# First attention: equal score pieces, the causal mask added by TensorE, maxima over whole banks

**Profile.** One profiled execution on the slowest core, in us unless ns is written; L12 is line 12 of the kernel. 1 busy time (PEld: TensorE's weight loads), 2 busy tenths in 40 slices (PEclk: granted clock), 3 DMA queues, 4 the chain that ended last, 5 costly groups with the idle time before them and its releaser, 6 DMA issues. The chain is left out here.

```text
span 508.2 us, 9419 instructions; the slowest of 8 cores (497.0 to 508.2 us)
## 1 busy us (share of the span) xinstructions
PE 403.8 (79%) x3281; PEld 259.0 (51%) x3281; DVE 350.9 (69%) x1157; ACT 301.3 (59%) x579; POOL 179.0 (35%) x311
## 2 busy tenths in 40 slices
PE   0893896889989999898776567399999999996235
PEld 0483463545454454454345234287877777664013
DVE  3658596898898988977333776676666656662693
ACT  1346773898787887887311667436555655562464
POOL 7100059634836637303340043224343443211100
PEclk9955797799999999999976888889999999999656
DMA  8960166759600000000002000010000000000000
GB/s 172 355 165 1 35 102 135 72 78 247 126 2 3 3 1 2 1 1 2 1 29 86 1 1 0 6 49 1 2 2 1 1 2 1 2 0 1 1 1 31
DMA packets 65969, 21.84 MB, mean 43 GB/s; under 512 B 53939, under 2 KB 63562, under 8 KB 65922
## 3 DMA queue, kind: packets, MB, share of 16 engines
q1 hardware_dynamic: 64650, 19.77, 17.5%
q10 hardware_dynamic: 1272, 1.48, 1.3%
HBM read 17.76 MB, written 3.48 MB: 42 GB/s over the span
## 5 line engine op out<-in xcount | busy, mean ns | idle before, releaser
L1017 ACT ACTIVATE heads_e<-heads_psB 128x512 f32<-128x512 f32 (+3 forms) x160 | 85.9, 560 | 24.4 <-PE heads_psB L1188 22.7
L2022 ACT ACTIVATE attn_e<-attn_masked_scores,attn_negm 128x709 f32<-128x709 f32 (+5 forms) x96 | 58.6, 612 | 50.0 <-DVE attn_negm L2069 50.0
L2069 DVE CUSTOM_DVE_ANT_0 attn_masked_scores<-attn_psS,attn_mask 128x709 f32<-128x709 f32 (+5 forms) x96 | 49.3, 560 | 23.8 <-PE attn_psS L2156 13.9
L1188 PE MATMUL heads_psB<-heads_qT,heads_kT 98*128 98x197 bf16 (+2 forms) x320 | 56.7, 267 | 8.0 <-ACT heads_e L1017 7.9
L1069 DVE CUSTOM_DVE_ANT_0 heads_masked<-heads_psA,raw_mask 128x454 bf16<-128x454 f32 (+3 forms) x128 | 50.7, 423 | 13.9 <-PE heads_psA L1177 13.7
L1177 PE MATMUL heads_psA<-heads_kT,heads_qT 96*128 96x454 bf16 (+6 forms) x256 | 56.6, 305 | 1.5 <-ACT heads_qT L993 1.0
L1205 PE MATMUL heads_psO<-heads_e,heads_v 128*32 128x197 f32 (+5 forms) x640 | 50.1, 371 | 1.4 <-POOL heads_e L973 1.4
L1064 DVE TENSOR_REDUCE heads_mpart<-heads_psA 128x1 f32<-128x512 f32 x64 | 41.4, 651 | 3.1 <-PE heads_psA L1177 3.0
L973 POOL TENSOR_SCALAR_AFFINE_SELECT heads_e<-heads_e 128x512 f32<-128x512 f32 (+1 forms) x48 | 27.3, 607 | 40.0 <-ACT heads_e L1017 40.0
L1188 PEld LDWEIGHTS heads_psB<-heads_qT,heads_kT 98*128 98x128 bf16 x320 | 26.7, 99 | 27.1 <-ACT heads_qT L997 10.5
L1177 PEld LDWEIGHTS heads_psA<-heads_kT,heads_qT 96*128 96x128 bf16 (+1 forms) x256 | 20.0, 103 | 29.6 <-DVE heads_mpart L1064 14.1
(11 more groups left out here) (380 smaller groups left out, 972.5 us busy)
## 6 DMA issues: line engine op xcount, KB each, us to landing
front_w<-in_L_ffn_w SPq DMA_DIRECT2D x2, 1024.0 KB, 15.3
q_scratch<-qkv_o SPq DMA_DIRECT2D x6, 256.0 KB, 2.2
raw_raw<-q_scratch SPq DMA_DIRECT2D x32, 48.0 KB, 2.9
front_w<-in_L_ffn_w_gate SPq DMA_DIRECT2D x1, 1024.0 KB, 11.5
front_w<-in_L_ffn_w_up SPq DMA_DIRECT2D x1, 1024.0 KB, 15.1
front_w<-in_L_ffn_w_down SPq DMA_DIRECT2D x1, 1024.0 KB, 14.0
all_wc<-in_L_attn_Wc SPq DMA_DIRECT2D x1, 1024.0 KB, 11.3
all_wq<-in_L_attn_Wq SPq DMA_DIRECT2D x2, 512.0 KB, 12.4
```

What stands on the lines that cost most here:

```text
L1017: act.activation(e[:, s, r, B_AT[u]:B_AT[u] + B_COLS[u]], psB[:, (r + u) % 2, 0:B_COLS[u]], ACT.Exp, scale=HD ** -0.5).then_inc(s_exp, 1)
L1188: last = pe.matmul(psB[:, (r + u) % 2, at:at + cols], kT[:, s, j * P:(j + 1) * P], qT[:, r, q0:q0 + cols], start=True, stop=True)
L2022: act.activation(e[0:rows, s, hh, E_AT[j]:E_AT[j] + w], masked[0:rows, u % 4, 0:w], ACT.Exp, bias=negm[0:rows, s, u:u + 1], scale=-1.0, ac ...
L2069: dve.tensor_tensor_reduce(masked[0:rows, u % 4, 0:w], psS[0:rows, b0:b0 + w], mask[0:rows, K_AT[j]:K_AT[j] + w], -1.0, 3e38, ALU.add, ALU ...
```

**Old kernel.**

| what | value |
| --- | --- |
| median of 3 runs | 506.49 us (505.45 to 511.72) |
| span of the profiled execution (slowest core) | 508.2 us |
| first to last start of an A score matmul, that core | 83.6 to 237.2 us |
| PE busy, share of the span | 403.8 us, 79% |
| DVE busy | 350.9 us, 69% |
| ACT busy | 301.3 us, 59% |
| POOL busy | 179.0 us, 35% |
| granted TensorE clock of the cores | 0.889 to 0.900 |

**Reference program.**

```python
scores = jnp.einsum('bhqd,bhkd->bhqk', q, k) / math.sqrt(HD)
causal = jnp.tril(jnp.ones((Sx, Sx), dtype=bool))
scores = jnp.where(causal, scores, -jnp.inf)
aw = jax.nn.softmax(scores, axis=-1)
...
aw = aw[:, :, 0] - lam * aw[:, :, 1]
attn = jnp.einsum('bhqk,bhkd->bhqd', aw, v) * (1.0 - LAMBDA_INIT)
```

**Patch.** The A scores now all have 128 query rows: key columns from 70 on go in pieces of 128 columns, four or three to a unit, and the first 70 key columns of all six row tiles make the fifth unit. For the pieces on the diagonal TensorE adds the mask by a matmul of the identity with the mask, accumulated in the bank. VectorE takes one reduction per unit, which gives a maximum for each piece, and one small reduction joins up to six of them for each row tile. The place of a row tile among the maxima is given by M_ORDER. The separate masked output is gone.

```diff
-A_TILES = [[(5, 0, 512, 0)], [(4, 0, Q_AT[4], 0)], [(3, 0, Q_END[3], 0)], [(2, 0, Q_END[2], 0), (4, Q_AT[4], P, Q_END[2])],
-           [(1, 0, Q_END[1], 0), (0, 0, Q_END[0], Q_END[1]), (5, 512, LAST, Q_END[1] + Q_END[0])]]
...
+FIRST = Q_AT[1]
+M_ORDER = [3, 5, 2, 1, 4, 0]
+A_TILES = [[(4, FIRST, 4 * P, 0)], [(5, FIRST, 4 * P, 0)], [(3, FIRST, 3 * P, 0), (5, FIRST + 4 * P, P, 3 * P)],
+           [(2, FIRST, 2 * P, 0), (1, FIRST, P, 2 * P)], [(i, 0, FIRST, n * FIRST) for n, i in enumerate(M_ORDER)]]
+
+A_MASKS = [(3 * P, 1, P), None, (2 * P, 2, P), (P, 2, P), ((NT - 1) * FIRST, 1, FIRST)]
+
+A_PIECES = [(4, P), (4, P), (4, P), (3, P), (NT, FIRST)]
+A_SLOTS = [slice(4 * NT + 2, 5 * NT), slice(NT + 2, 2 * NT), slice(3, 7), slice(2 * NT + 4, 3 * NT + 1), slice(1, NT * NT, NT)]
...
-                    if n == 0:
-                        dve.wait_ge(front.s_mask, 2)
-                    for u, tile in enumerate(A_TILES):
+                    for u, (pieces, cols) in enumerate(A_PIECES):
                         dve.wait_ge(s_A, AU * n + u + 1)
-                        for i, k0, cols, at in tile:
-                            rows, bank = Q_ROWS[i], (AU * n + u) % 3
-                            scores, far = psA[0:rows, bank, at:at + cols], mpart[0:rows, s, i % 2:i % 2 + 1]
-                            if k0 + cols < Q_END[i]:
-                                last = dve.tensor_reduce(far, scores, AX.X, ALU.max, negate=True)
-                            else:
-                                end = MASK_AT + Q_END[i] - Q_AT[i]
-                                if k0:
-                                    dve.wait_ge(s_max, AU * n + FAR_UNIT[i] + 1)
-                                last = dve.tensor_tensor_reduce(masked[0:rows, M_AT[i]:M_AT[i] + cols], scores, mask[0:rows, end - cols:end], -1.0, far if k0 else 3e38,
-                                                                ALU.add, ALU.min, negm[0:rows, s, i:i + 1])
-                        last.then_inc(s_max, 1)
+                        scores = psA[:, (AU * n + u) % 3, 0:pieces * cols].rearrange("p (n c) -> p n c", c=cols)
+                        dve.tensor_reduce(mparts[:, s, A_SLOTS[u]], scores, AX.X, ALU.max, negate=True).then_inc(s_max, 1)
                         between(u)
+                    dve.wait_ge(s_max, AU * n + AU)
+                    if n >= 2:
+                        dve.wait_ge(s_mS, n - 1)
+                    dve.tensor_reduce(negm[:, s, :], mparts[:, s, :].rearrange("p (i n) -> p i n", n=NT), AX.X, ALU.min).then_inc(s_fin, 1)
...
-                        last = pe.transpose(psMb[96:98, Q_AT[c]:Q_AT[c] + rows], mS[0:rows, s, c, :], k.ident[0:rows, 0:rows])
+                        last = pe.transpose(psMb[96:98, Q_AT[c]:Q_AT[c] + rows], mS[0:rows, s, M_ORDER.index(c), :], k.ident[0:rows, 0:rows])
...
-                    for i, k0, cols, at in A_TILES[u]:
-                        rows = Q_ROWS[i]
-                        last = pe.matmul(psA[0:rows, bank, at:at + cols], qT[0:96, r, Q_AT[i]:Q_AT[i] + rows], kT[0:96, s, k0:k0 + cols],
-                                         start=True, stop=True)
+                    for m, (i, k0, cols, at) in enumerate(A_TILES[u]):
+                        last = pe.matmul(psA[:, bank, at:at + cols], qT[0:96, r, Q_AT[i]:Q_AT[i] + P], kT[0:96, s, k0:k0 + cols],
+                                         start=(m == 0), stop=A_MASKS[u] is None)
+                    if A_MASKS[u] is not None:
+                        if n == 0 and u == 0:
+                            pe.wait_ge(front.s_mask, 2)
+                        at, pieces, cols = A_MASKS[u]
+                        last = pe.matmul(psA[:, bank, at:at + pieces * cols].rearrange("p (n c) -> p n c", c=cols), k.ident[:, :],
+                                         mask[:, MASK_AT:MASK_AT + cols].unsqueeze(1).to_broadcast([P, pieces, cols]), start=False, stop=True)
                     last.then_inc(s_A, 1)
```

More of the change, by code:

```diff
@@ L703 @@
 Q_END = [min(at + rows, T) for at, rows in zip(Q_AT, Q_ROWS)]
-A_TILES = [[(5, 0, 512, 0)], [(4, 0, Q_AT[4], 0)], [(3, 0, Q_END[3], 0)], [(2, 0, Q_END[2], 0), (4, Q_AT[4], P, Q_END[2])],
-           [(1, 0, Q_END[1], 0), (0, 0, Q_END[0], Q_END[1]), (5, 512, LAST, Q_END[1] + Q_END[0])]]
-FAR_UNIT = {5: 0, 4: 1}
-M_AT = [sum(Q_END[:i]) for i in range(NT)]
+FIRST = Q_AT[1]
[5 more added lines that the diff above has]
+A_SLOTS = [slice(4 * NT + 2, 5 * NT), slice(NT + 2, 2 * NT), slice(3, 7), slice(2 * NT + 4, 3 * NT + 1), slice(1, NT * NT, NT)]
 AU = len(A_TILES)
@@ L910, in stage_heads @@
         kT = sb("kT", [ST, 2, TP], BF16)
-        mpart, negm = sb("mpart", [P, 2, 2]), sb("negm", [P, 2, NT])
+        mparts, negm = sb("mparts", [P, 2, NT * NT]), sb("negm", [P, 2, NT])
         mS = sb("mS", [P, 2, NT, 2], BF16)
-        masked = sb("masked", [P, sum(Q_END)], BF16)
         e = sb("e", [P, 2, QH, PT_COLS])
@@ L931, in stage_heads @@
         s_K, s_kT, s_Q, s_qT, s_M, s_mT = sem("k_turned"), sem("kT_ready"), sem("q_turned"), sem("qT_ready"), sem("m_turned"), sem("mT_ready")
-        s_A, s_max, s_mh, s_mS = sem("scoresA"), sem("maxed"), sem("m_high"), sem("mS_ready")
+        s_A, s_max, s_fin, s_mh, s_mS = sem("scoresA"), sem("maxed"), sem("parts_joined"), sem("m_high"), sem("mS_ready")
         s_B, s_exp, s_pv, s_oT, s_oturn, s_on = sem("scoresB"), sem("exps"), sem("pv"), sem("oT_ready"), sem("o_turned"), sem("o_read")
@@ L1029, in _ @@
                 dve.wait_ge(front.s_stored, 48 * TILES)
-                dve.memset(negm[:, :, :], 0.0).then_inc(s_initv, 1)
+                dve.memset(mparts[:, :, :], 3e38).then_inc(s_initv, 1)
                 dve.memset(oT[:, T:TP], 1.0).then_inc(s_initv, 1)
@@ L1054, in maxima @@
                 def maxima(n, s, between):
-                    if n == 0:
-                        dve.wait_ge(front.s_mask, 2)
-                    for u, tile in enumerate(A_TILES):
+                    for u, (pieces, cols) in enumerate(A_PIECES):
                         dve.wait_ge(s_A, AU * n + u + 1)
-                        for i, k0, cols, at in tile:
-                            rows, bank = Q_ROWS[i], (AU * n + u) % 3
-                            scores, far = psA[0:rows, bank, at:at + cols], mpart[0:rows, s, i % 2:i % 2 + 1]
-                            if k0 + cols < Q_END[i]:
-                                last = dve.tensor_reduce(far, scores, AX.X, ALU.max, negate=True)
-                            else:
-                                end = MASK_AT + Q_END[i] - Q_AT[i]
-                                if k0:
-                                    dve.wait_ge(s_max, AU * n + FAR_UNIT[i] + 1)
-                                last = dve.tensor_tensor_reduce(masked[0:rows, M_AT[i]:M_AT[i] + cols], scores, mask[0:rows, end - cols:end], -1.0, far if k0 else 3e38,
-                                                                ALU.add, ALU.min, negm[0:rows, s, i:i + 1])
-                        last.then_inc(s_max, 1)
+                        scores = psA[:, (AU * n + u) % 3, 0:pieces * cols].rearrange("p (n c) -> p n c", c=cols)
+                        dve.tensor_reduce(mparts[:, s, A_SLOTS[u]], scores, AX.X, ALU.max, negate=True).then_inc(s_max, 1)
                         between(u)
+                    dve.wait_ge(s_max, AU * n + AU)
+                    if n >= 2:
+                        dve.wait_ge(s_mS, n - 1)
+                    dve.tensor_reduce(negm[:, s, :], mparts[:, s, :].rearrange("p (i n) -> p i n", n=NT), AX.X, ALU.min).then_inc(s_fin, 1)
                 def negate(n, s, u):
                     if u == 0:
-                        dve.wait_ge(s_max, AU * n + AU)
+                        dve.wait_ge(s_fin, n + 1)
                         if n >= 2:
```

**Effect.** The edit cost 1.3% of the run time.

The changed kernel took 517.64 us (median of 5 runs, 514.18 to 529.83); the kernel before, run beside it on the same chip, took 511.72 us (5 runs, 505.45 to 512.47). The ratio, from undisturbed runs of both, is 1.0134 with a 95% interval of 1.0077 to 1.0191: slower by 1.3%, some 7 us. The profiled execution has a span of 512.5 us (508.2 before).

What follows compares the result with a forecast made beforehand. TensorE and ScalarE together were taken to bound most of the first attention. Of at most 0.45 us a head added to TensorE, about half should vanish, leaving +0.15 us a head, 5 us: 511 us, range 500 to 520.

Steps and rivals of the forecast that it cites:

- That TensorE and ScalarE set the pace, not VectorE: First attention: in 20 us TensorE is busy 18.69, VectorE 17.84, ScalarE 16.40 us; VectorE's gaps are waits for TensorE's late units.
- What VectorE saves: Maxima of the first attention: from 3.64 us a head to about 3.15 plus a 0.2 us join; saves 0.25 us, 8 in all.
- a freer VectorE: First attention: what a less loaded VectorE gives back, with TensorE's waits for ScalarE, should absorb about half of TensorE's added cost.
- the forecast's other half: First attention: TensorE's waits for ScalarE, with what a freer VectorE gives back, should absorb about half of TensorE's added cost.
- What TensorE pays: A scores in TensorE's queue: masks 0.3 to 0.46 us, short pieces about 0.1 us; at most 0.45 us a head, 14 us.
- its small part: A scores on TensorE: the six short pieces cost about 0.1 us a head more in weight loads.
- How much of it comes through: First attention: about half of TensorE's added cost should vanish, leaving +0.15 us a head, 5 us.
- the written sum: First attention: TensorE's at most 0.45 us a head, about half of it vanishing, put at +0.15 us a head, 5 us.
- The other side: First attention: the bank handshake with VectorE sets the pace, masks fit TensorE's gaps, 0.25 us a head come through: 498 us.
- The place in the queue: First attention: at most 0.45 us a head lands in TensorE's in-order queue, ahead of the scores that ScalarE waits for.

**Why the prediction was right, and where it was off.**

**The cause.** Once its loads are through, the first attention repeats the same pattern for every group of four heads, and the loss is in this pattern. The change is slower because it moves the causal mask of the scores that the row maxima are taken from onto TensorE, the engine that has least to spare. TensorE gets four mask matmuls a head with 710 more columns, 1.18 us for each group of four heads at the full clock, and the group lengthens from 20.07 to 21.01 us. With the masks left out of the changed kernel the group took 20.12 us; with matmuls of zeros of the same shapes added to the kernel before, and VectorE untouched, it took 20.95 us.

**That TensorE and ScalarE set the pace, not VectorE: right for TensorE and VectorE, argued for ScalarE.** With every reduction of the changed kernel halved, VectorE's work in a group fell from 17.03 to 12.18 us and the group stayed at 21.01 us. This is also why the lighter maxima brought nothing. That ScalarE has a part in the pace rests on the waits alone: in each group ScalarE and TensorE wait for each other, and no run gave ScalarE less or more to do.

**What VectorE saves: about as said, and worth nothing.** The forecast was 0.25 us a head. By the durations of its maxima it is 0.32 us (3.64 us before, 3.13 us and 0.19 us for the small reduction that joins them after); by its busy time in a group, in which overlapping records count once, it is 0.87 us, 0.22 us a head. But the forecast also let a freer VectorE give part of it back, and that step failed for the periodic part: without the masks the group took 20.12 us, not less than the 20.07 us of the kernel before, although VectorE had 1 us less to do. What absorbed part of TensorE's extra work was TensorE's own slack, as the forecast's other half had it: its busy time rose by 1.30 us a group, its idle time fell by 0.36 us, and what is left is the 0.94 us.

**What TensorE pays: the term was over-sized at the top, and its small part was wrong.** The masks were put at 0.3 to 0.46 us a head and the short pieces at 0.1 us more in weight loads. The masks take 710 columns at 2.4 GHz, 0.30 us (one of 256 columns held TensorE's queue for 0.11 us). The short pieces and the join together cost 0.05 us a group, 0.01 us a head: without the masks the changed kernel's weight loads were busy for 0.18 us more in a group than before (10.42 against 10.24 us), its matmuls for 0.03 us more (18.79 against 18.76 us).

**How much of it comes through: under-sized.** The forecast let about half of the cost vanish and came to +0.15 us a head; measured are 0.24 us, some three quarters of the masks' 0.30 us (0.22 us with the matmuls of zeros in the kernel before). Its sum also doesn't add up: 0.3 to 0.46 us and 0.1 us are 0.4 to 0.56 us a head and not at most 0.45, and half of that is 0.20 to 0.28 us, 6 to 9 us over 32 heads; the +0.15 us fits only half of 0.30 us, the masks at their lower bound. So the written sum gave +5 us, and the kernel lost 1.3% (0.8 to 1.9%), about 7 us; the stage itself lost 5.8 us on the middle core. That the direction came out is the mechanism's merit; that 5 us came so near is in part luck. The forecast of 511 us was also counted from 506.49 us, and beside the changed kernel's 517.64 us the kernel before took 511.72 us, so that 5 of the 7 us between forecast and measured time are the starting point.

**The other side, in which TensorE's waits for banks that VectorE has to empty set the pace and 0.25 us a head come through: excluded for the periodic part** by the halved reductions, and by the zero matmuls, which cost 0.88 us a group in the kernel before, whose VectorE was as busy as ever, against 0.89 us that the masks cost in the changed one.

**The place in the queue.** The forecast spoke of masks that land ahead of the scores that ScalarE waits for. With the scores for ScalarE's exponentials issued ahead of the masked scores for the maxima in each step, ScalarE's waits fell from 4.1 to 3.3 us a group, but the group only from 21.01 to 20.83 us. So another order wins little back; as it moves scores and masks together, it doesn't tell what the place of the masks alone costs.

**What to carry to other kernels.**

Before work is moved from one engine to another, compare their idle time in the stage and test which of them sets its period: one run with an engine's work cut in half showed here that nothing could be won on it. Adding a mask by a matmul with the identity was no free ride on a TensorE that was over 90% busy in the stage: the streamed columns were paid at their full count, and three quarters of that came out in the time. Where a stage is periodic, the distance between two recurring instructions resolves 0.02 us here, while the kernel's whole time scatters by several us.

**What the runs showed of the hardware.**

- Short matmuls in a row, each with its own weights, cost next to nothing beyond their columns here: twelve score matmuls a head in place of eight, six of them of 70 columns, left the group within 0.05 us. But a matmul of 16 columns, added to the kernel before, still held the queue for 0.03 us, which is some 70 columns' worth at 2.4 GHz. The Trainium skill, "TensorE: Matmul & The Clock Gate", section "Wait — 56ns, not 53.3ns?", says that starts never come closer than about 25 ns, however few the columns. The 0.03 us agree.
- At the start of the stage the clock went from 1.2 to 2.4 GHz earlier in the changed kernel. On core 7 it was granted 0.50 until 87 us and 1.00 from 88 us on; before, it was at 0.50 until 95 us, TensorE being busy throughout the last of those microseconds in both. Counted from the stage's first score matmul, the rise came after 3 to 4.5 us on all eight cores of the changed kernel, after 9 to 13 us before, after 3 to 6.5 us with the zero matmuls in the kernel before, and after 9 to 11.5 us with these cut to 16 columns each. The first full group of four heads took 14.75 us on the middle core against 15.16 us before (where single cores took 14.55 to 15.48 us), 14.97 us with the zero matmuls, and 15.06 us with the masks left out of the changed kernel: 0.2 to 0.3 us that the added matmuls give back. The second group takes as much away again in the changed kernel, 17.23 us against 16.90 us before, though not with the zero matmuls (16.89 us on the middle core). Why the rise came earlier stays open. In the first group, unlike the later ones, VectorE counts: with each maximum taken over half of the columns it took 14.08 us on the middle core.
- The third group of four heads, in which DMA loads of weights keep the DMA engines three quarters busy and more, took 20.45 or 20.46 us on five cores of the changed kernel and 20.58, 21.25 and 21.70 us on the others, while before it was within 0.02 us on all eight. On core 3, the one with 21.70 us, TensorE sat idle for 1.14 us with nothing shown that it waited for. Longer third groups stood on one to four cores of other runs too (up to 23.96 us with the halved reductions, 20.83 us against 19.63 us without the masks, 21.41 us against 20.42 us with the zero matmuls), but on none of the kernel before. The cause stays open; it adds 1.25 us on core 3, the slowest core of the profiled execution.
